# Fetching the layer 1 operand stacks in four head groups per batch instead of two pieces

**Profiler page.** The page is one execution under the profiler, slowest core; times in us unless marked ns, Lnnn a source line. Parts: engine busy times, 40 slices in busy tenths (PEclk is TensorE's granted clock), DMA queues, the critical chain, the costliest instruction groups (busy, mean ns, idle before and its releaser), DMA issues.

```text
span 499.6 us, 7520 instructions
## 1 busy us (share of the span) xinstructions
PE 429.0 (86%) x2675; PEld 250.7 (50%) x2675; DVE 293.3 (59%) x666; ACT 234.2 (47%) x445; POOL 111.3 (22%) x137
## 2 busy tenths in 40 slices
PE   2868989999887998867796897899999999888886
PEld 1412223334232573363443554699889977673544
DVE  1788778886823554753675591266346633963662
ACT  1311567776677534714563364344365354523240
POOL 7201111111110110001451131166246524321000
PEclk9955799999799999996887598799999999799999
DMA  6284714300011000570068300000000000000000
GB/s 181 85 195 129 152 45 106 64 2 1 3 28 32 0 2 1 159 168 17 4 193 167 60 3 3 1 0 1 1 3 1 0 1 1 0 2 0 1 21 22
DMA packets 27378, 23.17 MB, mean 46 GB/s; under 512 B 13926, under 2 KB 25598, under 8 KB 26766
## 3 DMA queue, kind: packets, MB, share of 16 engines
q1 hardware_dynamic: 27342, 22.70, 18.7%
HBM read 17.23 MB, written 5.24 MB: 45 GB/s over the span
## 4 chain that ended last, share of the span: by engine, by line
PE 57%; DVE 10%; DMA 7%; ACT 6%; issue 5%; SPq 3%; ACTq 0%; DVEq 0%
PE ps L957 8%; PE ps L949 8%; PE ps L520 6%; DMA KS<-parts_layer 6%; PE ps L510 4%; PE ps L490 3%; PE ps L937 2%; PE ps L831 2%; SPq L344 2%; PE ps L884 2%; PE ps L742 2%; ACT PT L1641 1%; PE ps L652 1%; PE ps L669 1%; PE ps L638 1%
## 5 line engine op out<-in xcount | busy, mean ns | idle before, releaser
L1641 ACT ACTIVATE PT<-ps 128x512 f32<-128x512 f32 x128 | 69.9, 601 | 54.0 <-PE ps L510 53.9
L1075 DVE TENSOR_REDUCE negm<-ps 128x1 f32<-128x512 f32 x128 | 81.1, 682 | 20.1 <-PE ps L490 19.9
L490 PE MATMUL ps<-KS,QS 72*128 72x512 bf16 x128 | 57.3, 455 | 8.3 <-DMA KS<-parts_layer 8.0
L1904 POOL TENSOR_TENSOR late<-late 128x544 f32<-128x544 f32 (+1 forms) x36 | 41.8, 1163 | 75.3 <-ACT late L1766 75.3
L949 PE MATMUL ps<-late 128*128 128x136 f32 x384 | 54.0, 285 | 0.9 <-DVE late L1475 0.8
L510 PE MATMUL ps<-QS,KS 75*128 75x512 bf16 x128 | 50.3, 408 | 3.8 <-DMA QS<-negT 2.1
L949 PEld LDWEIGHTS ps<-late 128*128 128x128 f32 x384 | 49.7, 195 | 3.8 <-DVE late L1475 3.4
L1766 ACT ACTIVATE late<-ps 128x544 f32<-128x544 f32 x48 | 29.9, 624 | 44.4 <-PE ps L949 44.4
L957 PE MATMUL ps<-late 128*128 128x136 f32 (+1 forms) x288 | 41.2, 286 | 2.8 <-DVE late L1464 2.8
L1464 DVE SCALAR_TENSOR_TENSOR late<-ps,late 128x544 f32<-128x544 f32 (+1 forms) x36 | 22.9, 636 | 35.2 <-ACT late L1766 35.0
L957 PEld LDWEIGHTS ps<-late 128*128 128x128 f32 x288 | 38.5, 198 | 6.3 <-DVE late L1464 4.9
(11 more groups left out here) (246 smaller groups left out, 722.4 us busy)
## 6 DMA issues: line engine op xcount, KB each, us to landing
QS<-parts_layer SPq DMA_DIRECT2D x6, 360.0 KB
KS<-parts_layer SPq DMA_DIRECT2D x6, 360.0 KB
parts_layer<-early SPq DMA_DIRECT2D x16, 128.0 KB, 2.9
parts_layer<-QS SPq DMA_DIRECT2D x8, 160.0 KB, 1.8
parts_layer<-early SPq DMA_DIRECT2D x8, 160.0 KB, 1.9
QS<-parts_layer SPq DMA_DIRECT2D x3, 384.0 KB
KS<-parts_layer SPq DMA_DIRECT2D x3, 384.0 KB
QS<-parts_layer SPq DMA_DIRECT2D x3, 288.0 KB
```

Of the source, the lines that this page charges most:

```text
L490: mm(bank(m % 3), QS0[b][0:PROD, h, tile(u % NT)], KS0[b][0:PROD, h, :], start=True, stop=True).then_inc(S["smax_ps"], 1)
L1075: v.tensor_reduce(negm[:, g % 2, u:u + 1], bank(m % 3), AX.X, ALU.max, negate=True).then_inc(S["smax_done"], 1)
L1641: f(PT[:, k % 2 * 4 + n % GH, :], bank(3 + n % 3), ACT.Exp, scale=MAPS).then_inc(S["exp_done"], 1)
L1904: g_.tensor_tensor(Fl[l][:, :, at:WA], Wl[l][:, :, at:WA], W2l[l][:, :, at:WA], ALU.subtract).then_inc(S["f_ready"], 1)
```

**Timings so far.**

| what | before |
|---|---|
| median of 3 runs | 499.05 us (494.98 to 505.79) |
| profiled execution, own time | 501.37 us |
| profiled execution, span | 499.6 us |
| mean granted TensorE clock | 0.904 |
| PE / PEld busy | 429.0 us (86%) / 250.7 us (50%) |
| DVE / ACT / POOL busy | 293.3 / 234.2 / 111.3 us |
| DMA | 23.17 MB, 27378 packets, mean 46 GB/s |
| chain that ended last | PE 57%, DVE 10%, DMA 7%, ACT 6%, issue 5%, SPq 3% |
| of that, DMA KS<-parts_layer | 6% of the span |

**Computes.**

```python
x = x + attn0(cond0(x))
x = x + ffn0(adapter0(x))                      # selected experts
x = x + attn1(cond1(x))                        # the change acts here
x = x + ffn1(adapter1(x))

def attn1(x):
    Q, K, V = heads(x @ Wq.T + bq), heads(x @ Wk.T + bk), heads(x @ Wv.T + bv)
    Q_lm, K_lm = segment_means(Q), segment_means(K)
    kernel_1 = softmax(Q @ K_lm.T)
    kernel_2 = softmax(Q_lm @ K_lm.T)
    kernel_3 = softmax(Q_lm @ K.T)
    return merge(kernel_1 @ iterative_inv(kernel_2) @ (kernel_3 @ V))
```

**Modification.** In layer 1 every batch is fetched in four groups of four heads, six DMAs each, and each group has its own semaphore, shared by the two batches. `landmark_scores(g)` waits for its own group. Batch 1's fetch of a group first waits until batch 0's has landed. The issue order for batch 1 is group 0, `landmark_rows(2)`, groups 1 to 3, `landmark_rows(3)`; before it was heads 0 to 3, `landmark_rows(2)`, heads 4 to 15, `landmark_rows(3)`. Layer 0's fetches stay the same and only name the new semaphores.

```diff
@@ block.sync, layer 1
             send(0, 1, parts1)
             sp.wait_ge(S["st_ps"], UN * NG)
-            fetch(0, 1, slice(0, GH), S["first_heads"])
-            fetch(0, 1, slice(GH, H), S["stacks_in"][0])
+            for g in range(NG):
+                fetch(0, 1, slice(GH * g, GH * g + GH), S["heads_in"][g])
             for g in range(2):
                 landmark_rows(g)
             send(1, 1, parts1)
             sp.wait_ge(S["st_ps"], UN * G)
-            fetch(1, 1, slice(0, GH), S["first_heads"])
-            landmark_rows(2)
-            fetch(1, 1, slice(GH, H), S["stacks_in"][1])
+            for g in range(NG):
+                sp.wait_ge(S["heads_in"][g], landmark_stacks(0, g))
+                fetch(1, 1, slice(GH * g, GH * g + GH), S["heads_in"][g])
+                if g == 0:
+                    landmark_rows(2)
             landmark_rows(3)
@@ block.tensor
             def landmark_scores(g):
                 b, h0 = g // NG, g % NG * GH
-                if g % NG == 0:
-                    pe.wait_ge(S["first_heads"], stack_in(1 + b))
-                elif g % NG == 1:
-                    pe.wait_ge(S["stacks_in"][b], stack_in(1))
+                pe.wait_ge(S["heads_in"][g % NG], landmark_stacks(b, g % NG))
```

More of the change, by code:

```diff
@@ L67 @@
 mv_ready rstd_ready const_ready step_dve stored
-y0_ps y0_ready qk_ps v_ps rot_cos rot_done part_a res_a part_b part_c parts_out_0 parts_out_1 parts_out_2 parts_out_3 stacks_in_0 stacks_in_1 first_heads ones_rows vaug_ready
+y0_ps y0_ready qk_ps v_ps rot_cos rot_done part_a res_a part_b part_c parts_out_0 parts_out_1 parts_out_2 parts_out_3 heads_0 heads_1 heads_2 heads_3 ones_rows vaug_ready
 smax_ps smax_done negT_ps neg_copy neg_step neg_split neg_rows_0 neg_rows_1 st_ps exp_done av_ps outT_ready otr_ps o_ready
@@ L120, in build @@
             S[n] = ctx.enter_context(nc.semaphore(n))
-        S["stacks_in"] = (S["stacks_in_0"], S["stacks_in_1"])
+        S["heads_in"] = [S[f"heads_{g}"] for g in range(NG)]
         S["parts_out"] = [S[f"parts_out_{n}"] for n in range(4)]
@@ L288, in build @@
         parts_out = lambda n, layer: 16 * (PARTS if n % 2 == 0 else WINDOW) * (layer + 1)
-        stack_in = lambda layer: 16 * STACK_DMAS * (layer + 1)
+        STACK_IN = 16 * STACK_DMAS
+        landmark_stacks = lambda b, g: STACK_IN * (b + (2 if g < NG - 1 else 1))
         first_count = lambda g, it: FIRST_PRODUCTS.index((g, 2 * it + 1)) + 1
@@ L360, in _ @@
             send(0, 0, parts0)
-            fetch(0, 0, slice(0, GH), S["first_heads"])
-            fetch(0, 0, slice(GH, H), S["stacks_in"][0])
+            fetch(0, 0, slice(0, GH), S["heads_in"][0])
+            fetch(0, 0, slice(GH, H), S["heads_in"][1])
             send(1, 0, parts0)
@@ L372, in _ @@
             neg_rows(0)
-            fetch(1, 0, slice(0, H), S["stacks_in"][1])
+            fetch(1, 0, slice(0, H), S["heads_in"][2])
             neg_rows(1)
@@ L480, in s_max @@
                 b, h = g // NG, g % NG * GH + u // NT
[L481 to L484, removed]
+                if u == 0 and g in (0, 1, NG):
+                    pe.wait_ge(S["heads_in"][min(g, 2)], STACK_IN)
                 if m == 0:
```

**Outcome.** The edit saved 1.6% of the run time.

| what | before | after |
|---|---|---|
| median of 17 runs each | 501.34 us (494.78 to 507.74) | 491.28 us (486.39 to 494.99) |
| ratio after to before | | 0.9837, 95% interval 0.9804 to 0.9871 |
| span of the profiled execution | 499.6 us | 490.7 us |
| mean granted TensorE clock | 0.904 | 0.927 |
| chain that ended last, DMA | 7% | 2% |

The runs fall into a faster and a slower state; the ratio compares the means of the fast runs of both kernels, and so is not the quotient of the two medians, which is 0.980.

A forecast was written before the change was run, and what follows sets the result against it. The prediction took a chain to bound the kernel: stacks land, then TensorE starts the next head group. Gains 6.45 + 2.6 + 0.7 = 9.75 us, less some 0.3, took 499.05 to 489.6 us, 8 in 10 between 481 and 496.

The forecast's parts named there:

- Batch 0's wait: At group 1's scores after the transpose of x3, TensorE's idle 6.45 us for heads 4 to 15 goes.
- new small waits: Unplaced small waits that the change would bring, some 0.3 us taken off the summed gains.
- The clock behind it: From 228 to 237 us TensorE ran at mean clock 0.71; at full clock 9.00 us become about 6.4, gaining 2.6.
- Batch 1's wait stays under another name: Batch 1's 4.99 us idle moves to group 3's value scores, awaiting landmark rows; only 0.7 us is gained.
- The queue serves in order: Landmark rows issued behind all stacks on the same queue land only after them; a weight load there took 10.0 us.
- The total: Whole kernel: gains of 9.75 us less some 0.3 for small waits, from 499.05 to 489.6 us.
- the early landing of the rows: In batch 1, rows in early would also remove the 4.99 us and part of the low clock: about 481 us.

**Why the prediction was right, and where it was off.**

The prediction was 489.6 us from 499.05, a ratio of 0.981; measured was 0.9837 (0.9804 to 0.9871), medians 501.34 and 491.28 us. The main cause of the outcome is batch 0: the scores of heads 4 to 7 no longer wait for heads 8 to 15, and with that wait goes the half-clock stretch behind it. With batch 0 alone in four groups, the time from the transpose of x3 to the first value scores of group 3 fell from 56.48 to 47.75 us; with both batches it fell to 46.99. Its time, 491.85 us and a ratio of 0.9805 (0.9708 to 0.9902), can't be told from that of the whole change. With batch 1 alone in four groups batch 0's wait and its low clock stayed, and the same time was 57.70 us. In batch 1 the wait was not taken away but renamed, so little was gained there.

- **Batch 0's wait, forecast 6.45 us less some 0.3 of new small waits.** Right. TensorE's idle stretch of 6.45 us became one of 0.34 us, for the copy of x3 on ScalarE. The transfers were as fast as assumed: the second group's scores started without a wait, 0.5 us after the transpose had started.
- **The clock behind it, forecast 2.6 us, as the price of the idle stretch.** Right. From the transpose of x3 to the first `condition_out` matmul of batch 1 the time fell by 8.60 us; 6.45 - 0.34 = 6.11 of it is idle time, which leaves 2.5 us. The granted clock there went from 0.71 on average to 1.00. With batch 0 put back to two pieces it was 0.69 again, behind a wait of 7.66 us. The Trainium skill, "TensorE: Matmul & The Clock Gate", Part 1, says of the gate that "the default state is throttled, and activity releases the throttle"; the traces agree, with 0.50 behind the waits in batch 1, 7.28 us after the change and 7.82 us with batch 0 alone in four groups.
- **Batch 1's wait stays under another name, forecast gain 0.7 us.** Right in the mechanism; of the gain one profile each shows 0.0 to 0.9 us. The scores of group 5 and a first product for their maxima went ahead, and TensorE then waited 7.28 us for the landmark rows of group 3, three DMAs of 5 KB each, at the end of the queue. The time from the first `condition_out` matmul to that point fell by 0.89 us; with batch 1 alone in four groups, the time from the end of batch 0's wait to that point was 49.39 us, 49.37 before, so nothing was gained. Against the first issue of batch 1's fetch the value scores came 22.3 us later before (277.27 - 255.01) and 21.8 us after (269.92 - 248.15): the drain of all sixteen heads set them in both.
- **The queue serves in order, so the rows come in only behind the heads; read from a weight load that took 10.0 us to land.** Shown by issuing those rows ahead of the last heads. Behind three of batch 1's four groups the wait fell from 7.28 to 2.00 us, behind two of the four to nothing. The issue itself started some 2.4 and 3.7 us earlier, so a delay that is fixed from the time of issue would have left 4.9 and 3.6 us. The Trainium skill, "DMA: Bandwidth & Descriptors", section "Queues, rings and completion order", says that each DMA engine consumes the descriptors of a ring in order, and that a semaphore's increment lands only after that engine's earlier writes; the kernel after and these two runs agree.
- **The total.** The two terms in the touched part measure 8.60 + 0.89 = 9.49 us in the profiles, where 9.45 was forecast. The ratio of the runs gives some 8.2 us (0.0163 of 501.34) with an interval of 6.5 to 9.8, so the forecast is inside. Profile against profile 0.6 us of it are lost again in parts that the change does not touch: +2.14 ahead of it, -2.45 and +0.9 behind it.

One thing stays open. Between the value scores of group 3 and the first product of the inverse the profile of before took 2.45 us longer than that of after, nearly all of it at the end of the landmark stage. Windows there (length; busy us of PE, PEld, DVE, ACT and POOL; clock; DMA; GB/s), of the kernel before, of the kernel after, of that with batch 1 alone in four groups, and of that with the whole change and the rows of group 3 issued behind three groups:

```profile
305.00:310.00 5.00, 4.53 (x37) 2.69 (x36) 0.00 (x0) 1.76 (x4) 0.00 (x0) 0.66 0.02 6
310.00:315.00 5.00, 4.22 (x43) 2.35 (x41) 0.38 (x2) 2.07 (x5) 0.00 (x0) 0.68 0.00 0
```

```profile
297.60:302.60 5.00, 4.52 (x39) 3.33 (x39) 0.00 (x0) 1.70 (x4) 0.00 (x0) 0.75 0.02 5
302.60:306.00 3.40, 2.62 (x42) 1.61 (x41) 0.38 (x2) 1.73 (x4) 0.00 (x0) 1.00 0.00 0
```

```profile
305.60:310.60 5.00, 3.74 (x50) 2.45 (x49) 0.37 (x2) 2.93 (x6) 0.00 (x0) 1.00 0.03 6
```

```profile
290.00:295.00 5.00, 4.95 (x44) 2.86 (x34) 0.00 (x0) 1.10 (x3) 0.00 (x0) 0.66 0.03 6
```

The clock was 0.66 and 0.68 over 10 us in the first, 0.75 over 5 us in the second, 1.00 in the third and 0.66 again in the fourth, behind the same idle gaps of 0.3, 0.5 and 0.8 us. So the low clock there comes with the change as well as without it; whether the change has a part in how often can't be told from one profile each. The time with batch 1 alone in four groups (ratio 0.9891, 0.9789 to 0.9992) leaves open whether that is worth next to nothing or 2%, and its profile, 2.5 us shorter than that of before, gained 3.3 us behind the value scores of group 3 and none ahead of them.

The forecast also named the early landing of the rows as the case in which more comes off. The run with those rows behind three groups points that way, with a ratio of 0.9718 (0.9629 to 0.9806), whose interval just meets that of the change. In its profile the time from the transpose of x3 to the value scores of group 3 fell by a further 5.1 us, to 41.91 us, but that to the first product of the inverse by 2.7 us only. The run with them behind two groups shows how such a gain is given back: TensorE kept the full clock for one group longer, and then stood 6.82 us at the next group's rows, which SyncE had not issued; its ratio was 0.9788 (0.9693 to 0.9883).

**What to carry to other kernels.**

Splitting a transfer helps only if the next thing that its consumer needs is not behind the rest of the same transfer. List, in the consumer's program order, what each step waits for, and in the queue's order, when each of these lands: the first that is late is the new wait, and a few kilobytes behind megabytes on one queue are as late as the megabytes, as here 15 KB behind 2.9 MB. The price of a wait on TensorE is the idle time and the low clock behind it, so count both, 6.1 and 2.5 us here.

**What the runs showed of the hardware that was not expected.**

- The time that SyncE takes to issue a DMA varies with what stands before it: of three loads of 256 KB each, issued one after the other while the stacks drained, the first took 0.48 us to issue in the kernel before, the next 3.28 and the third 5.43 us (below). Issues behind them, small and urgent ones too, wait for SyncE itself: with the rows of group 3 behind two groups of heads, the rows of group 4 were split by 265.5 us and issued at 273.64. Why the issue gets slow no run took apart.

```profile
266.55 0.48 SPq L301 DMA_DIRECT2D early<-in_wg  x1
267.08 3.28 SPq L301 DMA_DIRECT2D early<-in_wu  x1
270.40 5.43 SPq L301 DMA_DIRECT2D early<-in_wd  x1
```

- A wait of 2.00 us at the value scores was followed by 8.02 us in which TensorE was busy without a gap at a mean clock of 0.57; shortening a wait from 7.28 to 2.00 us did not save the clock.
- Eighteen DMAs of 120 KB drained about as fast as six of 360 KB: the last packets over 2 KB, the size of the heads' packets, had moved 19.5 us after the first issue of batch 1's fetch in two pieces before (274.5 us) and 19.9 us after it in four after (268.0 us). TensorE went on 1.7 and 1.9 us later, at 276.23 and 269.92 us.
